# A selective scan on one core: the residual joins the output product on TensorE, and the step sizes are made by ScalarE and GpSimd

## The diff under test

In the scan alone:

1. `outward` gets a third matmul, identity times x of the block, into the same bank; the sum with x is then in PSUM. DVE's `add` goes. ScalarE's `take_sum` writes the bank to x at its step 8.
2. ScalarE's copy of B is four steps ahead instead of two (COPIED), TensorE's broadcast six instead of four (AHEAD). At step 7 ScalarE copies no row of B; at step 8, behind `take_sum`, it copies two.
3. max(v, 0) is a Relu on ScalarE (`positive`, into a new buffer `above`) at steps 7 and 11; the sum with the logarithm is made by GpSimd (`step_size`). DVE's two instructions go.
4. GpSimd's work for the next block is one instruction at a time behind the `dbx` of steps 8 to 15, instead of four behind step 11 and two behind step 14. For block 0 it is a chain of four for each half.
5. ScalarE's preparation is set apart anew over steps 4 to 11, and its blocks 0 and 1 are written out ahead of the loop.

The core of the diff:

```diff
-    AHEAD = 4
-    COPIED = 2
+    AHEAD = 6
+    COPIED = 4
...
                 for h in range(2):
-                    mm = pe.matmul(out_ps[:, :], w["out_w"][:, h], gated[:, h], start=(h == 0), stop=(h == 1))
-                mm.then_inc(out_mm, 1)
+                    pe.matmul(out_ps[:, :], w["out_w"][:, h], gated[:, h], start=(h == 0), stop=False)
+                pe.matmul(out_ps[:, :], w["ident"], tok(x, b), start=False, stop=True).then_inc(out_mm, 1)
...
+            def positive(b, u, h):
+                act.activation(above[:, h], inp[:, u, 4 + h], ACT.Relu).then_inc(above_ready, 1)
+
+            def take_sum(b):
+                act.wait_ge(out_mm, 1 + b + 1)
+                act.activation(tok(x, b), out_ps[:, :], ACT.Copy).then_inc(added, 1)
...
-                    if n + COPIED < STATE:
-                        copy_b(b, n + COPIED)
-                    elif not last:
-                        copy_b(b + 1, n + COPIED - STATE)
+                    if n == OUT_AT + 4 and not first:
+                        take_sum(b - 1)
+                    if n == OUT_AT + 4:
+                        copy_b(b, n - 1 + COPIED)
+                    if n != OUT_AT + 3:
+                        if n + COPIED < STATE:
+                            copy_b(b, n + COPIED)
+                        elif not last:
+                            copy_b(b + 1, n + COPIED - STATE)
...
+            def step_size(b, u, h):
+                pool.wait_ge(above_ready, 2 * b + h + 1)
+                pool.wait_ge(mended, 2 * b + h + 1)
+                pool.tensor_tensor(dt[:, u, h], above[:, h], log1[:, h], ALU.add).then_inc(dt_ready, 1)
...
-            def step_size(b, u):
-
-                for h in range(2):
-                    if isinstance(b, int) and b == 0:
-                        dve.wait_ge(mended_first, h + 1)
-                    else:
-                        dve.wait_ge(mended, 4 * b + 2 + h + 1)
-                    dve.scalar_tensor_tensor(dt[:, u, h], inp[:, u, 4 + h], 0.0, log1[:, h], ALU.max, ALU.add
-                                             ).then_inc(dt_ready, 1)
...
-            def add(b):
-                dve.wait_ge(out_mm, 1 + b + 1)
-                dve.tensor_tensor(tok(x, b), tok(x, b), out_ps[:, :], ALU.add).then_inc(added, 1)
...
-                    if n == OUT_AT + 2 and not first:
-                        add(b - 1)
-                    if n == AT + 9 and not last:
-                        step_size(b + 1, 1 - u)
```

More of the change, by code:

```diff
@@ L2087, in mamba_scan @@
         lost = ph.sb("lost", [P, 2, T])
+        above = ph.sb("above", [P, 2, T])
         dt, dtx = ph.sb("dt", [P, 2, 2, T]), ph.sb("dtx", [P, 2, 2, T])
@@ L2103, in mamba_scan @@
         back = ph.sem("back")
[L2104 to L2105 removed]
+        above_ready = ph.sem("above_ready")
+        lost_ready, mended = ph.sem("lost_ready"), ph.sem("mended")
         dt_ready = ph.sem("dt_ready")
@@ L2229, in _ @@
             act.sem_inc(b_ready, 1)
+            act.sem_inc(added, 1)
             def copy_b(b, n):
@@ L2259, in logarithm, with sequence @@
                 act.activation(log1[:, h], small[:, h], ACT.Ln, bias=w["one"]).then_inc(soft, 1)
-            def sequence(b, u, last=False):
+            def sequence(b, u, first=False, last=False):
                 for n in range(STATE):
@@ L2300, in _ @@
                 logarithm(0, h)
+                positive(0, 0, h)
             for n in range(COPIED):
                 copy_b(0, n)
-            with act.Fori(0, NB // 2 - 1) as i:
+            sequence(0, 0, first=True)
+            sequence(1, 1)
+            with act.Fori(1, NB // 2 - 1) as i:
                 for u in range(2):
@@ L2307, in _ @@
             sequence(NB - 1, 1, last=True)
+            take_sum(NB - 1)
         @block.gpsimd
@@ L2311, in _ @@
             pool.sem_inc(dbx_ready, 2 * RB)
-            def mend(b):
-                for h in range(2):
[L2315 to L2337, removed]
+            pool.sem_inc(dt_ready, 2)
@@ new lines, in lose, with mend @@
+            def lose(b, h):
+                pool.wait_ge(back, 4 * b + 2 * h + 2)
+                pool.tensor_tensor(lost[:, h], small[:, h], lost[:, h], ALU.add).then_inc(lost_ready, 1)
+            def mend(b, h):
+                pool.wait_ge(soft, 1 + 6 * b + 3 * h + 3)
+                pool.wait_ge(lost_ready, 2 * b + h + 1)
+                pool.tensor_tensor(log1[:, h], log1[:, h], lost[:, h], ALU.add).then_inc(mended, 1)
+            def step_size(b, u, h):
+                pool.wait_ge(above_ready, 2 * b + h + 1)
+                pool.wait_ge(mended, 2 * b + h + 1)
+                pool.tensor_tensor(dt[:, u, h], above[:, h], log1[:, h], ALU.add).then_inc(dt_ready, 1)
@@ L2339, in sequence, with scale_input @@
+            def scale_input(b, u, h):
+                if h == 0:
+                    pool.wait_ge(loaded[u], 32 * (b // 2) + 32 if isinstance(b, int) else 16 * (b - u) + 32)
+                pool.wait_ge(dt_ready, 2 + 2 * b + h + 1)
+                pool.tensor_tensor(dtx[:, u, h], dt[:, u, h], inp[:, u, h], ALU.mult).then_inc(dtx_ready, 1)
             def sequence(b, u, last=False):
@@ L2348, in sequence @@
                                            ).then_inc(dbx_ready, 1)
[L2349 to L2355, removed]
+                    if last:
+                        continue
+                    if n == AT + 4:
+                        lose(b + 1, 0)
+                    if n == AT + 5:
+                        mend(b + 1, 0)
+                    if n == AT + 6:
+                        step_size(b + 1, 1 - u, 0)
+                    if n == AT + 8:
+                        lose(b + 1, 1)
+                    if n == AT + 9:
+                        mend(b + 1, 1)
+                    if n == AT + 10:
+                        step_size(b + 1, 1 - u, 1)
+                        scale_input(b + 1, 1 - u, 0)
+                    if n == AT + 11:
+                        scale_input(b + 1, 1 - u, 1)
+            for h in range(2):
+                lose(0, h)
+                mend(0, h)
+                step_size(0, 0, h)
+                scale_input(0, 0, h)
             sequence(0, 0)
@@ L2409, in gate, with sequence @@
                     dve.tensor_tensor(gated[:, h], y_ps[:, h], inp[:, u, 2 + h], ALU.mult).then_inc(gated_ready, 1)
-            def add(b):
-                dve.wait_ge(out_mm, 1 + b + 1)
-                dve.tensor_tensor(tok(x, b), tok(x, b), out_ps[:, :], ALU.add).then_inc(added, 1)
-            def sequence(b, u, first=False, last=False):
+            def sequence(b, u, first=False):
                 for n in range(STATE):
@@ L2435, in _ @@
             sequence(NB - 2, 0)
-            sequence(NB - 1, 1, last=True)
+            sequence(NB - 1, 1)
             times_c(NB - 1, STATE - 1)
             gate(NB - 1, 1)
-            add(NB - 1)
 PHASES = ("attn_a0", "norm", "ffn0", "norm", "mamba", "norm", "ffn0", "attn_a1", "ffn1", "attn_b1", "ffn1")
```

14 lines of the change are left out of this document (6 added, 8 removed).

## The computation

```python
dt = softplus(dt_lo @ dt_proj_w.T + dt_proj_b)
A = -exp(A_log)
def step(h, inp):                       # over t; 256 channels, 16 state indices n
    dt_t, B_t, C_t, x_t = inp
    h = exp(dt_t[..., None] * A[None]) * h + dt_t[..., None] * B_t[:, None, :] * x_t[..., None]
    return h, sum(h * C_t[:, None, :], axis=-1)
y = (ys + Dp * xc) * silu(z)
x = x + einsum('bti,di->btd', y, out_proj_w)
```

## The kernel as it stood

| | |
|---|---|
| median of 3 runs | 4804.76 us (4802.74 to 4805.66) |
| profiled execution, its own time | 4805.64 us |
| its span in the trace | 4803.9 us |
| mean granted TensorE clock | 0.937 of full |
| busy over the span | PE 3971.0, DVE 3364.8, ACT 2787.7, POOL 1931.9 us |
| the scan's 256 DVE scans | start 1318.8 to 2263.2 us |

### Its profile

One profiled execution on the slowest core, in us unless ns is written; L12 is line 12 of the kernel. 1 busy time (PEld: TensorE's weight loads), 2 busy tenths in 40 slices (PEclk: granted clock), 3 DMA queues, 4 the chain that ended last, 5 costly groups with the idle time before them and its releaser, 6 DMA issues. The chain is left out here.

```text
span 4803.9 us, 93217 instructions
## 1 busy us (share of the span) xinstructions
PE 3971.0 (83%) x30564; PEld 2015.6 (42%) x30564; DVE 3364.8 (70%) x7756; ACT 2787.7 (58%) x5581; POOL 1931.9 (40%) x2537
## 2 busy tenths in 40 slices
PE   7399999998777777777996999996997589998797
PEld 4144444463222222222731323232994244444696
DVE  3288898735799999998437999995114688886113
ACT  7255555567665555555784888885332367776332
POOL 3000000001287777776040254444553516556452
PEclk9699999999899999999996999998998799999898
DMA  7622222201600000000053333332664544443566
GB/s 250 171 78 78 75 80 77 65 0 40 218 14 28 28 28 28 28 29 13 0 207 105 87 94 85 92 88 73 210 213 162 199 108 115 110 110 83 181 214 197
DMA packets 500321, 487.63 MB, mean 102 GB/s; under 512 B 160194, under 2 KB 434755, under 8 KB 499808
## 3 DMA queue, kind: packets, MB, share of 16 engines
q1 hardware_dynamic: 481744, 444.87, 31.2%
q0 software_dynamic: 18160, 37.42, 2.2%
HBM read 322.65 MB, written 159.42 MB: 100 GB/s over the span
## 5 line engine op out<-in xcount | busy, mean ns | idle before, releaser
L1576 ACT ACTIVATE p_probs<-p_t_ps 128x512 f32<-128x512 f32 (+1 forms) x2304 | 1145.2, 550 | 521.5 <-PE p_t_ps L1360 195.0
L1382 PE MATMUL p_o_ps<-p_probs,p_v_st 128*32 128x256 f32 (+3 forms) x8704 | 721.4, 404 | 0.9 <-ACT p_probs L1576 0.6
L2347 POOL TENSOR_TENSOR p_dbx<-p_dtx,p_b_sb 128x512 f32<-128x512 f32 x512 | 634.6, 1268 | 148.9 <-ACT p_b_sb L2235 143.9
L1662 DVE TENSOR_REDUCE p_row_max<-p_s_ps 128x1 f32<-128x512 f32 x1024 | 638.5, 679 | 60.6 <-PE p_s_ps L1319 57.6
L1350 PE MATMUL p_t_ps<-p_t_q,p_t_k 50*128 50x512 bf16 (+3 forms) x3072 | 514.8, 332 | 149.9 <-ACT p_probs L1576 76.9
L2392 DVE TENSOR_TENSOR_SCAN p_state<-p_da,p_dbx 128x1024 f32<-128x1024 f32 x256 | 584.6, 2284 | 44.7 <-POOL p_dbx L2347 22.4
L1319 PE MATMUL p_s_ps<-p_s_k,p_s_q 48*128 48x512 bf16 (+3 forms) x3072 | 485.8, 337 | 83.4 <-DVE p_row_max L1659 32.2
L1659 DVE CUSTOM_DVE_ANT_0 p_tried<-p_s_ps,p_s_bias 128x512 bf16<-128x512 f32 (+3 forms) x1024 | 450.1, 486 | 124.7 <-PE p_s_ps L1319 115.0
L2184 PE MATMUL p_y_ps<-p_prod,c_ident 128*128 128x512 f32 x1024 | 521.6, 634 | 3.4 <-DVE p_gated L2409 3.4
L1659 DVE CUSTOM_DVE_ANT_0 p_tried<-p_s_ps,c_mask_row 128x512 bf16<-128x512 f32 (+3 forms) x1024 | 447.8, 486 | 89.0 <-PE p_s_ps L1319 74.9
L1257 POOL COPY p_v_st<-p_v_raw 128x128 f32<-128x128 f32 x192 | 55.8, 291 | 1057.5 <-PE p_o_ps L1382 1015.6
(11 more groups left out here) (305 smaller groups left out, 6925.9 us busy)
## 6 DMA issues: line engine op xcount, KB each, us to landing
p_wb<-in_w SPq DMA_DIRECT2D x142, 512.0 KB, 3.6
p_s_q<-stack_q SPq DMA_DIRECT2D x384, 96.0 KB, 2.3
p_s_k<-stack_k SPq DMA_DIRECT2D x384, 96.0 KB, 2.4
p_t_q<-stack_q SPq DMA_DIRECT2D x384, 96.0 KB
p_t_k<-stack_k SPq DMA_DIRECT2D x384, 96.0 KB
mamba_inputs<-p_out SPq DMA_DIRECT2D x16, 1536.0 KB, 5.6
p_raw<-routed_rows SPq DMA_DIRECT2D x142, 130.0 KB, 3.2
stack_q<-p_parts SPq DMA_DIRECT2D x48, 384.0 KB, 2.6
```

The costliest lines, as they stand in the source:

```text
L1382: mm = pe.matmul(o_ps[32 * j:32 * j + 32, at:to], v_st[:, g % 2, c, j, :], probs[:, g % 2, j, place[c] + at - first:place[c] + to - first] ...
L1576: act.activation(exps, tile, ACT.Exp, scale=scale).then_inc(expd, 1)
L1662: read = dve.tensor_reduce(found, scores, X, ALU.max)
L2347: pool.tensor_tensor(dbx[:, n % R, half(h)], dtx[:, u, h], b_sb[:, n % RB], ALU.mult).then_inc(dbx_ready, 1)
```

## A guess before measuring

DVE was taken to bound the scan. Savings of 78.8 + 4.1 = 82.9 us, less 13.0 (residual wait 6.3, clock 4, start 1.9, end 0.8), took 4804.8 to 4735 us; range 4722 to 4763.

## On the chip

Change in run time: -1.6%.

| | before | changed |
|---|---|---|
| median of 8 runs each | 4804.89 us (4802.74 to 4806.20) | 4729.28 us (4723.57 to 4731.07) |
| ratio, 95% interval | | 0.9841 (0.9830 to 0.9852) |
| span of the profiled execution | 4803.9 us | 4724.8 us |
| scan: from its table load to the next phase's | 1299.9 to 2274.8: 974.9 us | 1299.8 to 2199.5: 899.7 us |

The change made the kernel 1.6% faster, 75.6 us by the medians. In the two profiles the scan alone gave 75.2. The profiled spans differ by 79.1; the other 3.9 lie in phases that neither kernel changes. From the scan's end to the end of the span the twelve profiles of this study give 2525.2 to 2530.6 us, so this part moves by 5 us from run to run, with no order by kernel.

A forecast was written before the change was run, and what follows sets the result against it.

The forecast's parts named there:

- DVE sets the pace, and a block falls to its 16 steps and gates: Scan loop: DVE is the limit; a block of 59.79 us approaches 16 x 3.31 + 1.20 = 54.16.
- Addition, 1.41 a block: DVE's addition to x: 0.61 us work, 0.72 waiting for TensorE, the rest lost overlap; all goes.
- The wait for the exponentials, 1.31: DVE's scan waits 1.31 us a block for ScalarE's exponentials; 0.42 of it stays, bounds 0 and 1.31.
- the first rival: ScalarE as late as before at steps 8 to 10: 1.31 to 2.2 us a block, 4748 to 4762; chance 0.13.
- Step sizes and the wait for GpSimd, 1.20 + 1.61: Block end: DVE's two step sizes cost 1.20 us, its wait for GpSimd's dbx 1.61; both go.
- GpSimd in time by 2.3 to 2.8 us: GpSimd with 40 instructions a block delivers dbx that early, so its added work costs nothing.
- the second rival: GpSimd becomes the pace: a block of 57.4 us, 4777, or 4789 with all added work on the path; chance 0.08.
- The residual wait, 0.30 and 0.12: DVE still waits for exponentials ahead of the scans of steps 9 and 10: 15 x 0.42 = 6.3 us.
- The clock, 4 us: TensorE's granted clock is low around some additions; 0.75 us charged in five blocks, ends 0 and 8.
- The ends: Block 0's GpSimd chain adds 1.9 us at the scan's start; the last sum adds 0.8 at its end.
- the fourth: Low TensorE clock in every outward: 7.4 us of waiting a block, 61.6 in all, about 4829; chance 0.04.

The follow-up runs named there:

- experiment 7: Changed kernel with ScalarE's copies of B spread (one at step 8, two at step 12): 4724.70 us, ratio 0.9837; once more 4722.29 us, 0.9833.
- experiment 4: Changed kernel with the addition to x back on DVE at step 6, no matmul with x, no take_sum: 4744.40 us, ratio 0.9879.
- experiment 2: Changed kernel with the old lead in B (AHEAD 4, COPIED 2): 4766.04 us, ratio 0.9922 to the kernel before.
- experiment 5: Changed kernel with the step sizes back on DVE at step 13, both dtx at GpSimd's step 14: 4768.03 us, ratio 0.9928.
- experiment 1: Kernel before with only the longer lead in B (AHEAD 6, COPIED 4): 4805.96 us, ratio 1.0003.
- experiment 6: Changed kernel with two or four unread GpSimd instructions more behind dtx in step 15: 4728.19 us (0.9843) and 4761.05 us (0.9912).
- experiment 3: Changed kernel with one f32 matmul more, overwritten, in each outward product: 4741.29 us, ratio 0.9871 to the kernel before.

## Looking back

### Why the prediction was right, and where it missed

The forecast was 4735 us, the result 4729.3, in the range and in the forecast's own range of 4724 to 4745. Step by step:

- **DVE sets the pace, and a block falls to its 16 steps and gates.** Right: 54.61 measured, 54.16 + 0.42 forecast. With the last wait taken away it is 54.20 (experiment 7), 0.04 more than forecast, 0.6 us in all.
- **Addition, 1.41 a block.** Right as a cost of DVE; its worth beside the rest is 1.0 (experiment 4).
- **The wait for the exponentials, 1.31.** It fell to 0.41, with 0.42 forecast. Against the first rival the prediction held that half of the delay there is the addition, which is gone. That did not decide: in experiment 4 the addition is back, and there is no wait ahead of the scan of step 8. Nor is there one with the old lead (experiment 2) or with the step sizes on DVE (experiment 5). What these three share with the changed kernel is ScalarE's new order, in which the late copy of B no longer stands ahead of the exponentials of step 8. That the wait went by this order is inferred from what the others leave over; no run undoes the order alone. It is worth some 18 us: experiments 4 and 5 give back 16.7 and 40.8 of the scan's 75.2.
- **Step sizes and the wait for GpSimd, 1.20 + 1.61.** Right, and for the reason given: experiment 5 brought both back, 2.81 us a block and 40.8 us in the scan for 42 expected, while experiment 1 showed that the copies of B were not what held GpSimd.
- **GpSimd in time by 2.3 to 2.8 us.** It is 2.9 (experiment 6), so the second rival did not come. ScalarE: Activation LUTs (Trainium skill, Rules for kernel authors) gives relu, max, min, add and mul to VectorE and not to ScalarE. The trace agrees that the two are dearer away from VectorE: 0.52 us of ScalarE and 1.23 of GpSimd against 0.60 for DVE's one instruction. It did not decide: DVE was the engine without time to spare, and GpSimd's time was free up to 2.9 us.
- **The residual wait, 0.30 and 0.12.** Measured 0.30 and 0.11 in each of the 12 blocks of the loop. In blocks 1, 14 and 15, which are written out, it is 0.1 in all: in block 1 the second copy's trip took 0.48 of waiting instead of 0.56, and the exponentials of step 9 were all but in time. 15 x 0.42 = 6.3 was so 1.1 too much.
- **The clock, 4 us.** This is the term that failed, and most of the error. I took the windows of low clock as they were and charged 0.75 us for each of five. In the changed kernel there are none, 1.00 over the loops. In the kernel before such stretches cost little: the wait ahead of the scan of step 8 is 1.22 or 1.23 in every block of its loop, at 0.82 as at 1.00, and no block is more than 0.3 us above 59.73. Experiment 4, which met four such stretches, shows 0.3 to 0.9 us each, 0.55 in the mean. What the low stretches had before them is seen in the kernel with four more GpSimd instructions, where DVE waits 2.10 us and TensorE with it:

```profile
1772.00:1774.00 2.00, 0.34 (x2) 0.00 (x0) 1.95 (x1) 0.60 (x1) 2.00 (x2) 1.00 0.00 0
1774.00:1776.00 2.00, 0.40 (x2) 0.40 (x3) 2.00 (x3) 1.30 (x2) 2.00 (x3) 1.00 0.00 0
1776.00:1778.00 2.00, 2.00 (x4) 0.67 (x4) 2.00 (x2) 0.00 (x0) 2.00 (x3) 0.65 0.00 0
1778.00:1780.00 2.00, 2.00 (x4) 0.61 (x3) 2.00 (x4) 0.80 (x2) 2.00 (x3) 0.50 0.00 0
1780.00:1782.00 2.00, 1.89 (x5) 0.48 (x3) 2.00 (x1) 0.99 (x2) 2.00 (x3) 1.00 0.27 53
```

  TensorE is busy 0.34 and 0.40 of 2 us, then its clock is at the lower level for some 3 us, and back. In the changed kernel single windows of 0.29 to 0.46 us of work also occur, at 1.00, but no two such in a row. The kernel with still more work on TensorE keeps 1.00 (experiment 3); those in which DVE waits 1.4 to 2.1 us at the block's end (experiments 2, 5 and 6 with four more) have 0.96 to 0.98 over the loops, and 8 to 14 low stretches; with a wait of 0.72 us (experiment 4) there are 4, with two of 0.40 and 0.57 (experiment 3) none. So waits of 0.7 us and more, put back, brought low stretches back. TensorE: Matmul & The Clock Gate (Trainium skill, Part 1) says that idling lowers the clock and activity raises it; these windows agree, and those of experiment 4 do so less plainly, where the clock falls behind a single window of 0.72 us of work. Without the charge the forecast would have been 4731. I had cited the rule and left the charge in. Why the single windows of little work are followed by a low clock in experiment 4 and not in the changed kernel stays open.
- **The ends.** Start +1.5 instead of +1.9 (GpSimd's first `dbx` at 1317.63, 17.8 us after the table load, against 16.3), end +0.7 instead of +0.8.

The first rival, ScalarE as late as before, was wrong; so was the fourth, since the changed kernel's clock never fell in `outward`. The time given for the fourth leaves out the 7.4 us of waiting in block 1; by its own figures it is 4836, not 4829. Clock, residual, start and end, 4.0 + 1.1 + 0.4 + 0.1, less the 0.6 of the longer blocks, are 5.0 of the 5.3 us between the forecast's 69.9 and the scan's 75.2.

Two parts of the change were not tried apart: GpSimd's work for the next block one instruction at a time, and ScalarE's new order.

### What to carry to other kernels

Write out one period of the bounding engine from its timeline, price the unbroken part, and give each gap its own cause; here four pieces of 5.6 us gave a forecast to a tenth of a us a block, the clock's charge aside. Before charging for something seen in the kernel before, look whether it costs anything there, and whether its cause stays. The largest idle item of an engine that is not the bound can be worth nothing (as here 138.7 us of waits for B); an instruction's place in the order of the bounding engine can cost more than its time, as here 1.61 beside 1.20. A buffer's lead is worth what the consumer behind it needs: nothing before, 37 us with GpSimd 90% busy.

### What the runs showed of the hardware that was not expected

TensorE's low clock in this phase went when DVE's waits went: 0.95 over the loops with three waits a block, 1.00 with one of 0.2 us, although TensorE got one matmul more a block; low stretches came back with the waits of 0.7 us and more that experiments 2, 4, 5 and 6 (with four more) put back. Two GpSimd multiplications took 2.87 us while DVE ran an instruction with two SBUF inputs beside them, and a pair without it 2.49; the 2.87 came back with DVE's instruction in experiment 5. The same trip from ScalarE over TensorE and back is a little longer in the loop, where a wait's number is in a register, than in a written-out block: 0.56 against 0.48 us; that the register is the reason was not tested. The row of block 1, against the 0.56 shown above:

```profile
1401.52 0.60 ACT L2237 ACTIVATE p_b_sb<-p_b_ps 128x512 f32<-128x512 f32 x1 [0.48 <-PE p_b_ps L2161]
```
